# Cross-attention over 12 key chunks: value sums in groups of three chunks instead of two, with the key and value projections moved to other steps

**Trace summary.** One profiled execution on the slowest core, in us unless ns is written; L12 is line 12 of the kernel. 1 busy time (PEld: TensorE's weight loads), 2 busy tenths in 40 slices (PEclk: granted clock), 3 DMA queues, 4 the chain that ended last, 5 costly groups with the idle time before them and its releaser, 6 DMA issues.

```text
span 597.5 us, 15875 instructions
## 1 busy us (share of the span) xinstructions
PE 546.5 (91%) x6018; PEld 431.3 (72%) x6018; DVE 375.4 (63%) x761; ACT 337.1 (56%) x478; POOL 239.9 (40%) x201
## 2 busy tenths in 40 slices
PE   3888677999999999999999999999998888699996
PEld 3367444778778778777778787787786555599996
DVE  4961553666766766767667667667653677665654
ACT  1652126667667667667666666676665465535421
POOL 7492169733624525535436336246203305400000
PEclk9996557999999999999999999999997998899999
DMA  8344160073763764755745836737610030000001
GB/s 229 106 98 80 59 142 1 19 178 88 152 156 79 162 147 90 171 129 111 171 106 117 181 90 140 158 80 158 131 27 2 16 127 2 0 1 2 1 2 31
DMA packets 21790, 55.91 MB, mean 94 GB/s; under 512 B 6390, under 2 KB 14839, under 8 KB 21492
## 3 DMA queue, kind: packets, MB, share of 16 engines
q1 hardware_dynamic: 21748, 55.37, 39.7%
HBM read 18.03 MB, written 0.46 MB: 31 GB/s over the span
## 4 chain that ended last, share of the span: by engine, by line
PE 81%; DVE 7%; ACT 6%; issue 3%; POOL 1%; DMA 1%; DVEq 0%; ACTq 0%; POOLq 0%
PE st L464 25%; PE ms L464 19%; PE mx L464 18%; PE pv L464 18%; DVE part_max L1103 2%; ACT q_stack L1403 1%; POOL xn L1768 1%; DVE s_max L1189 1%; DMA x_sb<-in_x 1%; PE mx L833 1%; ACT q_f L1514 1%; DVE s_rel L1195 0%; DVE ffn L962 0%; ACT q_parts L1517 0%; DVE stats L952 0%
## 5 line engine op out<-in xcount | busy, mean ns | idle before, releaser
L1103 DVE TENSOR_REDUCE part_max<-mx 128x1 f32<-128x500 f32 x329 | 220.0, 678 | 126.0 <-PE mx L464 126.0
L1410 ACT ACTIVATE p<-st 125x896 f32<-125x896 f32 x192 | 176.0, 917 | 92.6 <-PE st L464 87.5
L464 PE MATMUL mx<-k_hi,q_blk 128*128 128x500 f32 x329 | 160.6, 499 | 3.5 <-ACT bias_b L1498 1.2
L464 PEld LDWEIGHTS st<-q_stack,k_stack 97*125 97x125 f32 x768 | 112.7, 191 | 19.1 <-issue 12.4
L464 PE MATMUL st<-q_stack,k_stack 97*125 97x224 f32 x768 | 119.8, 279 | 0.6 <-ACT q_stack L1403 0.6
L464 PE MATMUL pv<-p,v 125*32 125x112 f32 x3072 | 94.7, 263 | 1.4 <-ACT p L1410 1.4
L464 PEld LDWEIGHTS mx<-k_hi,q_blk 128*128 128x128 f32 x329 | 63.0, 196 | 33.5 <-DVE part_max L1103 26.8
L464 PEld LDWEIGHTS pv<-p,v 125*32 125x32 f32 x3072 | 70.9, 110 | 20.4 <-issue 14.4
L1702 POOL TENSOR_TENSOR k_hi<-k_f,ones 128x500 fp32r<-128x500 f32 x48 | 49.0, 1020 | 50.8 <-ACT k_f L1392 50.4
L1749 POOL TENSOR_TENSOR u_col<-u_mask 128x112 f32<-128x112 f32 x16 | 6.7, 420 | 137.5 <-DVE u_mask L1142 133.0
L1705 POOL TENSOR_TENSOR k_lo<-k_f,k_hi 128x500 fp32r<-128x500 f32 x48 | 60.3, 1257 | 3.8
(11 more groups left out here) (230 smaller groups left out, 635.6 us busy)
## 6 DMA issues: line engine op xcount, KB each, us to landing
k_stack<-k_hi SPq DMA_DIRECT2D x128, 187.5 KB, 4.6
ctx<-in_ctx_t SPq DMA_DIRECT2D x48, 250.0 KB, 2.7
k_stack<-k_lo SPq DMA_DIRECT2D x64, 187.5 KB, 4.8
w<-in_w SPq DMA_DIRECT2D x1, 2048.0 KB, 8.0
fw<-in_fw SPq DMA_DIRECT2D x1, 1029.0 KB, 11.8
xw<-in_xw SPq DMA_DIRECT2D x1, 516.0 KB, 4.6
mw<-in_mw SPq DMA_DIRECT2D x1, 450.5 KB, 4.9
x_sb<-in_x SPq DMA_DIRECT2D x1, 448.0 KB, 4.3
```

Source lines behind the costliest of these rows:

```text
L464: return pe.matmul(o, lhs, rhs, start=start, stop=stop, skip_group_check=True)
L1103: dv.tensor_reduce(part, scores, AX, ALU.max).then_inc(mx_read, 1)
L1410: ac.activation(split(p_sb[s % PB][:, :]), st[s % 2][0:CK, :, 0:HALF], ACT.Exp) \
```

**Timings so far.**

| | before |
|---|---|
| time, median of 3 | 599.81 us |
| profiled execution: own time / span | 599.32 us / 597.5 us |
| PE (TensorE matmul) busy | 546.5 us, 91% |
| DVE (VectorE) busy | 375.4 us, 63% |
| ACT (ScalarE) busy | 337.1 us, 56% |
| share of PE in the chain that ended last | 81% |
| exponential `p<-st`, one | 917 ns, x192 |
| `part_max<-mx`, one | 678 ns, x329 |
| `v<-ms` eviction, one | 592 ns, x48 |
| `k_f<-ms` eviction, one | 677 ns, x48 |

**Computes.**

```python
def _L0_xattn_ref(q, k, v, mask, wq, bq, wk, bk, wv, bv, wo, bo):
    ...
    Q = (q @ wq.T + bq).reshape(b, s, H, DK).transpose(0, 2, 1, 3)
    K = (k @ wk.T + bk).reshape(b, -1, H, DK).transpose(0, 2, 1, 3)
    V = (v @ wv.T + bv).reshape(b, -1, H, DK).transpose(0, 2, 1, 3)
    scores = jnp.einsum('bhqd,bhkd->bhqk', Q, K) / np.sqrt(DK)
    scores = jnp.where(mask == 0, jnp.float32(-1e-09), scores)
    att = jax.nn.softmax(scores, axis=-1)
    x = jnp.einsum('bhqk,bhkd->bhqd', att, V)
    x = x.transpose(0, 2, 1, 3).reshape(b, s, H * DK)
    return x @ wo.T + bo
```

**Modification.** Value sums are issued for three chunks at a time, at steps 0 (the last three chunks of the batch before), 3, 6 and 9, instead of two at every even step. The key projections stand at steps 1, 2 and 4 (before: 1, 3, 5), the value projections at 5, 7 and 11 (before: 7, 9, 11), and the row products stay at 8 and 10. The waits on the shared bank follow the new order. ScalarE reads the same lists of steps, so its evictions move along; VectorE's order is unchanged.

```diff
-KEY_STEPS, VALUE_STEPS, ROW_STEPS, DEN_STEP = (1, 3, 5), (7, 9, 11), (8, 10), 10
+KEY_STEPS, VALUE_STEPS, ROW_STEPS, DEN_STEP = (1, 2, 4), (5, 7, 11), (8, 10), 10
+PV_STEPS = 3
...
@@ value_product
                 else:
-                    wait(pe, row_done, b.count(2, n))
+                    wait(pe, *((v_done, b.count(NKB, 1)), (row_done, b.count(2, 2)))[n - 1])
...
@@ row_product
                 else:
-                    wait(pe, v_done, b.count(NKB, n + 1))
+                    wait(pe, *((v_done, b.count(NKB, 2)), (row_done, b.count(2, 1)))[n])
...
@@ iteration of TensorE
                     if s == 0 and i.plus(-1).within(B):
-                        for n in (NC - 2, NC - 1):
+                        for n in range(NC - PV_STEPS, NC):
                             pv_product(i.plus(-1), n)
-                    elif s > 0 and s % 2 == 0 and i.within(B):
-                        for n in (s - 2, s - 1):
+                    elif s > 0 and s % PV_STEPS == 0 and i.within(B):
+                        for n in range(s - PV_STEPS, s):
                             pv_product(i, n)
```

**Estimate beforehand.** TensorE was taken to set the pace of an iteration of about 23 us. Saving 0.72 us and giving back 0.44 us left 0.28 us net over 15 full iterations, about 4 us: 596 us, range 592.5 to 600.8 us.

**Effect.** Run time went up by 0.88%.

The kernel after the change takes 602.67 us, the median of 14 runs (598.96 to 606.05), against 599.12 us for the kernel before in 14 runs beside it (594.14 to 600.42). The ratio is 1.0088, with a 95% interval of 1.0062 to 1.0114: about 5 us slower (the medians differ by 3.6 us, the means by 5.1 us).

What follows compares the result with a forecast made beforehand.

Steps and rivals of the forecast that it cites:

- the end of the iteration: Step 10 without its burst: some 0.33 us new waiting for the negated maxima, about 0.1 us later row eviction; together 0.44 us.
- the bursts themselves: Value sums on TensorE: two chunks take 0.90 us, about 0.17 us of it filling and draining; three take 1.27 us.
- leaving a burst, the product behind it: Row-maximum product after value sums: 0.42 us instead of 0.23 us, so 0.19 us saved for each of two bursts removed.
- the moved keys and values just fit: Shared bank of key and value projections: 0.89 us of other products between neighbours holds a 0.68 us eviction, at no cost.
- The saving: Four value-sum bursts instead of six per iteration: 2 x (0.17 + 0.19) = 0.72 us less on TensorE.
- The way to the other side that the forecast named: Bursts grow in full proportion, saving only 0.38 us; step 10's chain costs 0.6 us; about 603 us; chance of slower 0.18.

**Why the prediction was wrong.**

The prediction said 596 us, about 4 us faster: 0.72 us saved per iteration by two bursts less (a burst is a run of value sums issued together), 0.44 us given back at the end of the iteration, and nothing lost by the moved key and value projections. The kernel became slower instead, 602.67 us against 599.12 us in the median and about 5 us by the ratio, and the period of an iteration went from 23.21 to 23.55 us.

**The main cause of the slowdown is the end of the iteration.** It costs 0.50 us per iteration, as much as the fewer bursts save (0.48 us); the loss that is left is about the 0.32 us that the moved projections cost at their shared bank. With value sums at steps 0, 3, 6 and 9, step 10 has no burst to cover the chain of last maximum, negation, row product, exponential and row eviction. From the end of the last large maximum product to the start of the row eviction it took 1.86 us before, of which the burst and the switch out of it were 0.95 us, and 1.41 us after without them: 0.50 us more per iteration. Two runs show it from both sides. Emptying step 10 in the kernel before, with its two chunks moved into the next burst and nothing else changed, raised the period from 23.21 to 23.47 us. Putting a burst of two chunks back at step 10 of the changed kernel, taken from the bursts beside it, lowered the period from 23.55 to 23.30 us and brought the way to the row eviction back to 1.86 us; the time was 598.98 us against 599.32 us for the kernel before, no difference that the runs can tell.

**The forecast named this wait and sized it nearly right** (0.44 us, measured 0.50). The row product waits 0.32 us for the negated maxima, where 0.33 us of new waiting was forecast, and then the exponential holds up the eviction. The sign came out wrong because of other terms, above all two: a wait at the shared bank that was put at nothing, and a saving put too high. Per iteration, as the mean of two neighbouring iterations of either chain of waits:

| term | forecast, us | measured, us |
|---|---|---|
| the bursts themselves: six of two chunks against four of three | -0.34 | -0.25 |
| leaving a burst, the product behind it | -0.38 | -0.23 |
| end of the iteration, step 10 | +0.44 | +0.50 |
| second key and first value projection, shared bank | 0 | +0.32 |
| maximum product behind the first row product | 0 | +0.11 |
| key projection of step 1 | 0 | -0.09 |
| sum | -0.28 | +0.36 |

The measured terms make 0.36 us where the periods differ by 0.34 us.

**The step that failed is "the moved keys and values just fit".** Key and value projections share one bank, each waits until the one before has been evicted from it, and the prediction set 0.89 us of other products between two neighbours against an eviction of 0.68 us and put the cost at nothing. Measured, it is 0.32 us per iteration. Missing were the gaps before and after the eviction, and the weight load. Timeline of the changed kernel at step 2:

```profile
316.27 0.68 ACT L1393 ACTIVATE k_f<-ms,xw 128x500 f32<-128x500 f32 x1 [0.58 <-PE ms L465]
...
317.00 0.30 PEld L465 LDWEIGHTS ms<-ctx,xw 128*128 128x128 f32 x2 [0.26 <-ACT k_f L1393]
...
317.53 0.19 PEld L465 LDWEIGHTS mx<-k_hi,q_blk 128*128 128x128 f32 x1 [0.23 <-issue]
...
320.99 0.42 PEld L465 LDWEIGHTS ms<-ctx,xw 128*128 128x128 f32 x2
```

The first key projection left the chain at 316.16, its eviction ran from 316.27 to 316.95, and the second projection's load began at 317.00. Its turn on TensorE came at 317.05, so the bank was free in time for the matmul, but not for its weight load to run while the product before it still streams. For the third key projection, whose bank had long been free, the load began at 320.99, 0.40 us before its turn at 321.39. The second projection took 1.06 us in the chain where one whose bank is free takes 0.84 us (1.02 us in the mean of two iterations), and the first value projection 1.01 us in place of 0.87 us. This came back in every iteration: the loader sat idle for a key eviction 25 times, 5.0 us, and never before the change. No run takes these waits away by themselves, so their 0.32 us rests on the chains of waits. With the burst back at step 10 they remained, and the period stayed 0.09 us above the kernel before, in spite of one burst less.

The Trainium skill, "TensorE: Matmul & The Clock Gate", section "Step-by-step: what each phase is for", says that the engine can pull weight loads ahead of running matmuls while the matmuls keep their order. This trace agrees: the maximum product's load above begins at 317.53, and its turn in the chain comes at 318.11.

In these rows, then, a wait that ended 0.05 us ahead of a matmul's turn was still paid for, with a load that was no longer hidden.

**The saving was put too high:** 0.72 us forecast, 0.48 us measured. A burst of three took 1.29 us (forecast 1.27), an error of 0.02 us four times. The product behind a burst took 0.42 us in place of 0.23 where it was a maximum product, and the prediction counted these 0.19 us for both bursts that went. One of the two stood ahead of the small second row product, which took 0.28 us behind it. The first row product, with four such matmuls where the second has three, took 0.24 to 0.28 us with no burst ahead of it. So leaving that burst had cost about 0.04 us by estimate and not 0.19; a little more or less would only move between this row of the table and the end of the iteration.

**The first row product** was followed by a burst before, and is followed by a maximum product now, which took 0.33 to 0.35 us where 0.23 us is usual: 0.11 us that the forecast did not have.

**The way to the other side that the forecast named**, a burst that grows in proportion to its chunks and an end that costs 0.6 us, 603 us in all, met the time by luck and not by its reason: a burst of three took 1.29 us where proportion would give 1.35 us, the end cost 0.50 us, and the shared bank was not in it.

**What the halves of the change do alone can't be added.** With the grouping alone the period was 24.34 us and with the moved projections alone 24.09 us, both far worse than the two together. Some steps then held two projections or bursts between their maximum products and others none, and with the grouping alone a value projection also came right behind a row product and waited for its eviction.

**What to carry to other kernels.**

Where an engine works through its products in order, a block of work that is off every chain of waits may still be what hides one; before it is moved or merged, add up the chain of the other engines that runs beside it, here 0.68 us of maximum, 0.16 us of negation, a 0.92 us exponential and a 0.47 us eviction. When two products share a buffer, the time between them must hold the eviction, the gaps on both sides of it and the weight load of the next product: 0.89 us between two key projections cost 0.18 us in the mean for an eviction of 0.68 us.

**What the runs showed that was not expected.**

A burst of `n` chunks took 0.90, 1.29 and 1.67 us for two, three and four: 0.38 to 0.39 us per chunk and only 0.13 us for the burst itself, so joining bursts brings little beside the 0.19 us that a maximum product behind each takes longer.

With two buffers for the maximum products, the even spread over the steps of what stands between them (projections, row products, bursts) weighed more than its amount. With the projections moved and the bursts left at two chunks, a step with nothing between its maximum products put VectorE's 0.69 us into TensorE's chain, though VectorE is busy for only 61% of the span.

With the bursts one step later, the context transfer of 2.95 us from the last value projection to the key projection of step 1 came onto the path, waits for VectorE's maxima came with it, and the period rose to 24.89 us; in the kernel before, with a burst at step 0, the weight loader waited for it 0.5 us in all.
